# Self attention of a decoder on eight cores: compact transposed probabilities, row-tiled attended products, pairwise query layout, interleaved scores

## The diff under test

The probabilities are transposed into a buffer a quarter as large: `probsT` loses its axis of four, one transpose over 128 partitions takes the place of four over 32, and GpSimd's clearing of `probsT` is gone. The attended product of a tile, one product of 128 rows by 256 columns, becomes four of 32 rows by 64 columns, each into a bank of its own, for half of the tiles at a time; the results are copied out by ScalarE and VectorE and no longer by ScalarE alone. The queries are stored with two neighbouring positions side by side (written by two ScalarE instructions a head in place of one), and the attended rows `oT` with the positions innermost, so that the projection reads each head's 128 columns as one run. Half of the token transposes move behind the queries, the scores are issued between them and the folding of `m_heads`, and each half's two output tiles share a bank, a signal and an addition. Declarations that only change their place are left out below, and `fold_bias`, which holds the products of `crow` as before.

```diff
     SCALE = 1.0 / HD**0.5
...
+    qk = m.sb("queries", [D, S // 2, B, H, 2])
+    spread = m.sb("spread", [P, HT, 2, 2, BALL])
+    oT = qk[:, :, :, :, :].rearrange("d s b h e -> d (s b h e)").rearrange("d (b h s) -> d b h s", b=B, h=H)
...
-    probsT = m.sb("probsT", [P, U, HT, 4, 2 * Q])
...
+    probsT = m.sb("probsT", [P, U, HT, 2 * Q])
...
+    psum_bank = [ps_o[:, n, :] for n in range(4)] + [ps_s[0][:, :], ps_s[1][:, :], ps_x[0][:, :], ps_x[1][:, :]]
+    o_banks = [[(0, 1, 2, 3), (4, 5, 6, 7)], [(1, 2, 3, 4), (5, 6, 7, 0)]]
+    y_bank = [0, 1]
+    ACT_O = [[4, 2], [4, 2]]
     def place(h):
...
+    def o_view(u, half, k):
+        at = P * u + PP * IN * half
+        return oT[:, :, :, at : at + PP * IN].rearrange("d b h (i k e) -> d k (b h) i e", k=PP // 2, e=2)[:, k, :, :, :]
+    def o_bank(u, half, k):
+        return psum_bank[o_banks[u][half][k]].rearrange("d (i e q) -> d q i e", e=2, q=Q)
     OWN_TILES = 5
...
             normalise(pool, n, range(OWN_TILES, CT), xn_pool)
-        pool.wait_ge(q_mm, H)
-        for u in range(U):
-            pool.memset(probsT[:, u, :, :, :], 0.0).then_inc(zeroed, 1)
     @block.tensor
...
-            turn(2 * n)
-            turn(2 * n + 1)
+            if n >= 2:
+                turn(2 * n - 4)
+                turn(2 * n - 3)
         w.wait(pe, "sa_vp")
         wvT, wp, bv, bp = w["sa_wvT"], w["sa_wp"], w["sa_bv"], w["sa_bp"]
-        for n, h in enumerate(heads):
-            r, c = HD * (h % 2), h // 2
-            bank, at = place(h)
...
+        def fold_values(n):
+            for i in range(4 * n, 4 * n + 4):
+                h = heads[i]
+                r, c = HD * (h % 2), h // 2
+                at_bank, at = place(h)
+                mm = pe.matmul(ps_o[:, at_bank, P * at : P * at + P], wvT[r : r + HD, c, :], wp[r : r + HD, c, :], start=True, stop=True)
+            mm.then_inc(m_mm, 1)
...
+        def scores(u, some):
+            for i in some:
                 for k in range(4):
                     for e in range(2):
-                        s, i_all = PP * (HT * u + i) + 2 * k + e, HT * u + i
+                        s2, i_all = PP // 2 * (HT * u + i) + k, HT * u + i
                         mm = pe.matmul(ps_s[u][Q * k : Q * k + Q, BALL * (2 * i + e) : BALL * (2 * i + e) + BALL],
-                                       qk[:, s, :, :].rearrange("d b h -> d (b h)"),
+                                       qk[:, s2, :, :, e].rearrange("d b h -> d (b h)"),
                                        xallT[:, i_all, BALL * (2 * k + e) : BALL * (2 * k + e) + BALL],
                                        start=True, stop=True, skip_group_check=True)
-            mm.then_inc(scored, 1)
-        pe.wait_ge(m_ready, 4)
-        pe.wait_ge(crow_ready, 1)
-        for u in range(U):
-            pe.wait_ge(probsT_ready, u + 1)
-            for j in range(NSTEP):
...
-                                   probsT[:, u, 2 * j + g, :, :].rearrange("p k q -> p (k q)"), start=True, stop=True)
-                mm.then_inc(attended, 1)
+            return mm
+        pe.wait_ge(q_ready, H)
+        pe.wait_ge(xallT_ready, NTURN // 2)
+        for n in range(4):
+            turn(4 + n)
+            scores(0, range(4 * n, 4 * n + 2))
+            fold_values(n)
+            mm = scores(0, range(4 * n + 2, 4 * n + 4))
+        mm.then_inc(scored, 1)
+        pe.wait_ge(xallT_ready, NTURN)
+        scores(1, range(HT - 2))
+        fold_bias()
+        scores(1, range(HT - 2, HT)).then_inc(scored, 1)
...
+        def attend(u, half):
+            if u == 0 and half == 0:
+                pe.wait_ge(m_ready, 4)
+            elif u == 0:
+                pe.wait_ge(soft, 6 + 2)
+                pe.wait_ge(crow_ready, 1)
+            elif half == 0:
+                pe.wait_ge(o_copied, sum(ACT_O[0]))
+                pe.wait_ge(o_copied_dve, 8 - sum(ACT_O[0]))
+            else:
+                pe.wait_ge(x_out, B)
+            if half == 0:
+                pe.wait_ge(probsT_ready, u + 1)
+            for i in range(IN):
+                for k in range(4):
+                    rows, i_u = slice(2 * BALL * k, 2 * BALL * k + 2 * BALL), IN * half + i
+                    mm = pe.matmul(psum_bank[o_banks[u][half][k]][:, 2 * Q * i : 2 * Q * i + 2 * Q], xall[rows, HT * u + i_u, :],
+                                   probsT[rows, u, i_u, :], start=True, stop=True)
+            mm.then_inc(attended, 1)
+        def project(u):
+            pe.wait_ge(crow_ready, 1)
+            pe.wait_ge(o_copied, sum(map(sum, ACT_O[: u + 1])))
+            pe.wait_ge(o_copied_dve, 8 * (u + 1) - sum(map(sum, ACT_O[: u + 1])))
             for b in range(B):
-                if b == 0:
-                    pe.wait_ge(o_copied, NSTEP * (u + 1))
-                t = B * u + b
-                if t >= 2:
...
-                    pe.wait_ge(x_out, t - 1)
-                y = ps_x[t % 2][:, 0:D]
+                y = psum_bank[y_bank[u]][:, D * b : D * b + D]
                 pe.matmul(y, one[:, :], crow[:, :], start=True, stop=False)
                 for n, h in enumerate(heads):
-                    bank, at = place(h)
-                    mm = pe.matmul(y, oT[:, P * u : P * u + P, b, h], mh[:, bank, at, :], start=False, stop=(n == H - 1))
-                mm.then_inc(projected, 1)
+                    at_bank, at = place(h)
+                    mm = pe.matmul(y, oT[:, b, h, P * u : P * u + P], mh[:, at_bank, at, :],
+                                   start=False, stop=(n == H - 1))
+            mm.then_inc(projected, 1)
+        for u in range(U):
+            attend(u, 0)
+            attend(u, 1)
+            project(u)
     @block.scalar
...
             act.wait_ge(q_mm, n + 1)
-            act.activation(qk[:, :, :, h].rearrange("d (u s) b -> d u b s", u=U),
-                           ps_s[n % 2][:, :].rearrange("d (u b s) -> d u b s", u=U, b=B), ACT.Identity,
-                           bias=qbias[:, h : h + 1]).then_inc(q_ready, 1)
+            src = ps_s[n % 2][:, :].rearrange("d (u b s e) -> d u b s e", u=U, b=B, e=2)
+            for u in range(U):
+                op = act.activation(qk[:, S // 4 * u : S // 4 * u + S // 4, :, h, :].rearrange("d s b e -> d b s e"), src[:, u, :, :, :],
+                                    ACT.Identity, bias=qbias[:, h : h + 1])
+            op.then_inc(q_ready, 1)
+        def copy_turned(j):
+            act.wait_ge(xn_turned, j + 1)
+            act.activation(xallT[:, 4 * j : 4 * j + 4, :], ps_x[j % 2][:, :].rearrange("p (i t) -> p i t", t=P),
...
+        def soften(u):
+            act.wait_ge(soft, 6 * u + 2)
+            act.activation(probs[:, :, :], shifted[:, :, :], ACT.Exp, scale=SCALE).then_inc(exp_ready, 1)
...
                 all_norm[n + 1].invert(act)
-            for j in (2 * n, 2 * n + 1):
-                act.wait_ge(xn_turned, j + 1)
-                act.activation(xallT[:, 4 * j : 4 * j + 4, :], ps_x[j % 2][:, :].rearrange("p (i t) -> p i t", t=P),
-                               ACT.Copy).then_inc(xallT_ready, 1)
+            if n >= 2:
+                copy_turned(2 * n - 4)
+                copy_turned(2 * n - 3)
         for n in range(4):
-            act.wait_ge(m_mm, n + 1)
-            act.activation(mh[:, n, :, :], ps_o[:, n, :].rearrange("p (c d) -> p c d", d=D), ACT.Copy).then_inc(m_ready, 1)
+            copy_turned(4 + n)
+            copy_values(n)
+        soften(0)
         act.wait_ge(crow_mm, 1)
         act.activation(crow[:, :], ps_x[0][0:1, 0:D], ACT.Copy).then_inc(crow_ready, 1)
-        for u in range(U):
-            act.wait_ge(soft, 6 * u + 2)
-            act.activation(probs[:, :, :], shifted[:, :, :], ACT.Exp, scale=SCALE).then_inc(exp_ready, 1)
-        for n in range(U * NSTEP):
-            act.wait_ge(attended, n + 1)
-            act.activation(oT[:, 2 * PP * n : 2 * PP * n + 2 * PP, :, :].rearrange("d s b h -> d (s b h)"), ps_o[:, n % 4, :],
-                           ACT.Copy).then_inc(o_copied, 1)
+        def copy_o(u, half):
+            act.wait_ge(attended, 2 * u + half + 1)
+            for k in range(ACT_O[u][half]):
+                act.activation(o_view(u, half, k), o_bank(u, half, k), ACT.Copy).then_inc(o_copied, 1)
+        copy_o(0, 0)
+        soften(1)
+        copy_o(0, 1)
+        copy_o(1, 0)
+        copy_o(1, 1)
         take_logs(act)
...
+        def softmax(u):
             dve.wait_ge(scored, u + 1)
...
                 dve.tensor_tensor(spread[:, :, e, e, :], pick(probs[:, :, :]),
                                   pick(bcast(rinv[:, :], BALL, 2)), ALU.mult).then_inc(soft, 1)
             dve.wait_ge(soft, 6 * u + 6)
-            dve.wait_ge(zeroed, 3 + u)
-            for k in range(4):
-                rows = slice(Q * k, Q * k + Q)
-                op = dve.transpose(probsT[rows, u, :, k, :].rearrange("p i (e q) -> p i e q", e=2),
-                                   spread[rows, :, :, :, :].rearrange("p i e f t -> p i e (f t)"))
-            op.then_inc(probsT_ready, 1)
```

(105 more changed lines are left out.)

## What the kernel has to compute

```python
s, b, _ = inputs.shape                       # 16, 256, 128
kv = inputs @ Wkv + bkv
k, v = jnp.split(kv, 2, axis=-1)
q = inputs @ Wq + bq                         # q, k, v: (s, b, 16 heads, 64)
attn = jnp.einsum('sbhd,tbhd->bhst', q, k) * SCALE
attn = jax.nn.softmax(attn, axis=-1)
attn_vec = jnp.einsum('bhst,tbhd->sbhd', attn, v)
return attn_vec.reshape(s, b, H * HD) @ Wp + bp
```

## Where the time went without the edit

| what | us |
|---|---|
| time, median of 3 executions (335.9 to 349.56) | 336.31 |
| span of the profiled execution, slowest core (core 1) | 333.6 |
| spans of the eight cores | 319.0 to 333.6 |
| TensorE busy in the whole span | 274.2 (82%) |
| self attention: from the start to the last output tile's addition | 0 to 113.6 |
| queries (L52, L430) and transposes of the tokens | 18.7 to 42.6 |
| scores (L382), with gaps of up to 4.26 in which nothing is waited for | 46.15 to 61.21 |
| index operations of VectorE between 37.9 and 40.8, each | 0.28 to 0.56 |
| first half: attended (L397), projection (L407, L410) | 64.28 to 74.3, 74.98 to 90.3 |
| second half: attended, projection | 90.17 to 97.2, 97.93 to 113.3 |

### Profiler output for the unedited kernel

How to read it: one execution, slowest core, us unless ns; L and a number is a source line. 1 busy time by engine, 2 the same in 40 slices (tenths; PEclk the granted TensorE clock), 3 DMA queues, 4 the chain that set the end, 5 groups by cost and what they waited for, 6 DMA issues and landing times. The chain is left out here.

```text
span 333.6 us, 4803 instructions; the slowest of 8 cores (319.0 to 333.6 us)
## 1 busy us (share of the span) xinstructions
PE 274.2 (82%) x1796; PEld 212.1 (64%) x1796; DVE 206.9 (62%) x507; ACT 128.0 (38%) x256; POOL 59.6 (18%) x54
## 2 busy tenths in 40 slices
PE   1796874499999848999599999398799957999983
PEld 0774564479979834778488888255577743458641
DVE  3468799898000384962565555369677653687485
ACT  2369930150050027864332222187844431134110
POOL 1025460000000282423000000020444200042000
PEclk9999995579997878999789999578888885888856
DMA  6999790000000000000000000000000000000000
GB/s 153 298 242 322 200 301 13 2 2 0 0 2 0 1 0 0 2 0 2 0 0 2 0 1 2 0 1 0 3 0 1 0 2 0 0 0 2 0 17 17
DMA packets 8393, 13.23 MB, mean 40 GB/s; under 512 B 3497, under 2 KB 5938, under 8 KB 7986
## 3 DMA queue, kind: packets, MB, share of 16 engines
q1 hardware_dynamic: 8370, 12.93, 13.5%
HBM read 12.66 MB, written 0.26 MB: 39 GB/s over the span
## 5 line engine op out<-in xcount | busy, mean ns | idle before, releaser
L410 PE MATMUL sa_ps_x<-sa_m_heads,sa_queries 128*128 128x128 f32 x128 | 29.2, 391 | 0.0
L410 PEld LDWEIGHTS sa_ps_x<-sa_m_heads,sa_queries 128*128 128x128 f32 x128 | 28.4, 312 | 0.5
L1020 ACT ACTIVATE ge_silu_g<-ge_ps_g 128x512 f32<-128x512 f32 x18 | 10.8, 598 | 26.2 <-PE ge_ps_g L52 26.1
L397 PE MATMUL sa_ps_o<-sa_probsT,sa_x_all 128*128 128x256 f32 x64 | 17.1, 434 | 3.1 <-DVE sa_probsT L522 3.1
L52 PE MATMUL sa_ps_s<-sa_xnT,sa_a_halves 128*128 128x512 f32 x48 | 15.7, 452 | 4.2 <-ACT sa_queries L430 4.0
L453 ACT ACTIVATE sa_queries<-sa_ps_o 128x512 f32<-128x512 f32 x16 | 9.6, 597 | 22.1 <-PE sa_ps_o L397 22.0
L1097 DVE TENSOR_TENSOR ge_hT<-ge_silu_g,ge_ps_u 128x512 f32<-128x512 f32 x18 | 12.4, 688 | 8.8 <-PE ge_ps_u L52 5.4
L430 ACT ACTIVATE sa_queries<-sa_ps_s,sa_q_bias 128x512 f32<-128x512 f32 x16 | 17.2, 1171 | 1.5 <-PE sa_ps_s L52 1.3
L992 PEld LDWEIGHTS ge_ps_y<-g_w_ge_wd,ge_hT 128*128 128x128 f32 x144 | 17.3, 191 | 0.6
L397 PEld LDWEIGHTS sa_ps_o<-sa_probsT,sa_x_all 128*128 128x128 f32 x64 | 14.1, 223 | 5.5 <-issue 3.1
L52 PE MATMUL ge_ps_g<-ge_xT_halves,ge_wg_halves 128*128 128x512 f32 x54 | 17.4, 433 | 0.0
(11 more groups left out here) (353 smaller groups left out, 645.1 us busy)
## 6 DMA issues: line engine op xcount, KB each, us to landing
sa_x_all<-in_x_all SPq DMA_DIRECT2D x4, 512.0 KB, 11.2
g_w_ge_wg<-in_ge_wg SPq DMA_DIRECT2D x1, 1152.0 KB, 9.5
g_w_ge_wu<-in_ge_wu SPq DMA_DIRECT2D x1, 1152.0 KB, 12.4
g_w_ge_wd<-in_ge_wd SPq DMA_DIRECT2D x1, 1152.0 KB, 14.7
sa_wqT<-in_sa_wqT SPq DMA_DIRECT2D x1, 512.0 KB, 6.2
sa_wkT<-in_sa_wkT SPq DMA_DIRECT2D x1, 512.0 KB, 7.5
g_w_sa_wvT<-in_sa_wvT SPq DMA_DIRECT2D x1, 512.0 KB
g_w_sa_wp<-in_sa_wp SPq DMA_DIRECT2D x1, 512.0 KB
```

The costliest lines, as they stand in the source:

```text
L397: mm = pe.matmul(ps_o[:, n % 4, 256 * g : 256 * g + 256], xall[:, 2 * n + g, :], probsT[:, u, 2 * j + g, :, :].rearrange("p k q -> p (k q) ...
L410: mm = pe.matmul(y, oT[:, P * u : P * u + P, b, h], mh[:, bank, at, :], start=False, stop=(n == H - 1))
L1020: act.activation(sg[:, n % 2, :], ps_u[n % 2][0][:, :], ACT.Silu).then_inc(silu_ready, 1)
```

## A guess before measuring

The prediction took TensorE to bound the stage from the first attended product to its end, the projection being the largest part. Savings of 13.8 + 3 + 4 = 20.8 us off 336.3 gave 315.5 us, range 308 to 324.

## Measured

The edit saved 4.6% of the run time.

The kernel after takes 321.73 us (median of 4 executions, 320.33 to 323.65) where the kernel before takes 336.21: the ratio is 0.954, with a 95% interval of 0.941 to 0.968. The profiled execution took 323.65 us, its slowest core 321.9. The forecast of 315.5 us was 6 us too low, and the time lies inside its range.

The account below looks back on a forecast made before the run.

Parts of the forecast that it names:

- The step that failed: Projection: with attended rows loaded as one run, passes fall from 228 to 120 ns, 29.2 to 15.4 us, saving 13.8 us.
- Attended products and copies, 3 us forecast: Attended products, 17.1 us: 32-row tiles take 4 to 5 us a half, uncovered copies 2 to 3; 3 us saved.
- The early part, 4 us forecast: Before the attended products: transposes fall from 4.99 to 1.25 us, VectorE free 6.4 us sooner; 4 of 10 us counted.
- The sum: Whole kernel: savings of 13.8, 3 and 4 us make 20.8 off 336.3, giving 315.5 us; later stages unchanged.
- The other side: Projection: loads cost 220 ns whatever the stride, no 13.8 us gain, about 331 us; chances 0.05 within 2%, 0.02 slower.

## Looking back

### Why the prediction held in direction and missed 6 us

**Main cause: the layout of the attended rows that the projection loads.** The prediction said that the projection's passes took 228 ns because the stationary operand was read 32 elements apart, and would take 120 as one run. That was right, at the full clock. The whole change took the kernel from 336.2 to 321.7 us. With this layout alone put into the kernel before, the kernel took 323.5 us, 0.962 of the time before (0.952 to 0.972), and the stage ended 13.9 us sooner, by what the projection lost, 29.2 to 15.4 us. With the layout alone taken out of the changed kernel it took 335.8 us, as before the change. The Trainium skill says in "SBUF — State Buffer", section "Door 1: The DMA port swizzle", that consecutive accesses run at full rate while they fall into one line of 16 bytes, four fp32 elements, and that each step to a new line costs. Elements 128 bytes apart change the line every time, and the traces agree in direction: 228 ns against 120. No run here has a smaller gap, so that the line of 16 bytes is the reason is not shown; that the layout is the cause is.

**The step that failed: "at 120 ns the projection takes 15.4 us, so 13.8 us go".** It took 21.1 us on the slowest core and 18.74 on the mean of eight, so 8.1 and 10.4 us went. The price of 120 ns belongs to the full clock, and the prediction gave the clock no term. A tile is the projection's 32 passes for 128 output rows. The strided one took 7.3 us a tile at either clock, the compact one takes 3.84 at 2.4 GHz and up to 6.8 with most of the tile at 1.2. The new order leaves TensorE idle for 1.6 to 5.4 us ahead of each projection, and the clock was at half for part or most of the first tile in 12 of 16 cases (two projections on eight cores). In 11 of them it had been full in the attended products just ahead; in one, ahead of the slowest core's first projection, it was low since the scores, and the wait is not the cause. With those waits filled with unused products, no tile was slow, the projection took 15.4 us and the kernel 316.1, 0.944 of the time before, against 0.954 of the changed kernel. The intervals of the two overlap (0.933 to 0.956 and 0.941 to 0.968), so that part rests on the timelines. The new layout in the old order, with 0.69 us of idle time ahead of each projection, had no slow tile either.

**Attended products and copies, 3 us forecast.** On the mean they gave 3.0: 0.64 in the first half (from 10.11 to 9.47 us between the first attended product and the projection) and 2.32 in the second (from 7.60 to 5.28 between the two projections). At the full clock 64 passes of 32 rows take 2.0 us, 31 ns each, so both groups of a half take 3.8 us where the old products took 7.07; in the first half the gain is lost again, because VectorE copies two banks only after the second softmax, as the prediction had feared: the projection waited 5.2 us. With all four of those copies on ScalarE the projection started after 7.9 us and not 9.5.

One reading behind this term was wrong: that in the kernel before the copies held back the first half's attended products, 10.02 us for the second half's 7.07. It was the clock. In the kernel before, core 1 (passes begun in 1 us in brackets, then the clock), and a copy on ScalarE that was idle until TensorE had finished its bank:

```profile
66.00:67.00 1.00, 1.00 (x4) 0.50 0.00 0
...
71.00:72.00 1.00, 1.00 (x7) 1.00 0.00 0
```

```profile
71.74 0.60 ACT L453 ACTIVATE sa_queries<-sa_ps_o 128x512 f32<-128x512 f32 x1 [0.27 <-PE sa_ps_o L397]
```

The passes began 427 ns apart until 70 us, where the clock was 0.50, and 216 ns apart behind it and in the whole second half. On the eight cores the first half took 8.55 to 10.18 us, the longer the low clock reached into it. So the low clock was there to be priced before the change, and that this term came out as forecast is in part luck.

**The early part, 4 us forecast, gave 2.2.** The prediction counted 4 of 10 us for the single transpose and for a VectorE that is free 6.4 us sooner. The transpose takes 1.25 us for 4.99, and the index operation 0.29 for 6.76, as said. But VectorE then stood idle for 6.2 to 8.6 us until the scores came: the 6.4 us were not on the path. On the mean the scores begin at 38.7 us and not at 44.6, and yet end at 60.6 and not at 59.4, since their instructions come late (shown at the end). The attended products now start as the last score ends, where they waited 3.3 us for the softmax and the transposes. With the later stages' weights held back they started 3.8 us sooner on cores 4 to 7, 1.5 to 3.9 by the scatter of the other kernels.

**The sum.** 10.4, 3.0 and 2.2 make 15.6; the stage's end moved by 15.0 on the mean, as the products of the constant row and the last addition now take longer. The whole time moved by 14.5, where 20.8 were forecast. What the change adds besides the layout (32-row products, one transpose, earlier scores) gains 5.2 us by the mean of the timelines and gives 3.4 back in the clock of the projection, and 0.7 in smaller items: the stage ends at 96.5 us against 97.6 with the layout alone, a difference no larger than what the same early part scatters between runs.

**The other side**, that a load of 128 columns costs 220 ns whatever its stride, fell: 3.84 us for 32 passes. (By its own terms it would have given 332.3 us, 336.3 less the 4 of the early part, and not 331.)

### What to carry to other kernels

Where a product takes twice the time of its like elsewhere in the same kernel, compare how the stationary operand lies in memory before anything else, and let the copy out of PSUM pay for the order. A stage that was bound by operand reads hides a low clock (the strided tiles took 7.3 us at either level); once it is freed, price it at the clock that its waits leave, and count the waits that the new order opens. Read the granted clock beside a row before its length is put down to a wait: four buffers and a copy that waits for TensorE held nothing here. A vector engine that comes free sooner is worth nothing while its producer is late.

### What the runs showed of the hardware

- The strided pass cost 228 ns at both clocks (7.28 us a tile with the clock at 0.50 for half of it), the compact one 120 ns at 1.00. A pass of 128 rows by 256 columns took 216 ns at 1.00 and 427 at 0.50.
- A wait as short as 1.56 us stood before a fall of the clock to 0.50 on four of eight cores of the same run, and on the others not. On core 0 the clock then stood at 0.50 from 90 to 96 us, while TensorE worked without a pause.
- Score instructions came in blocks (256 small products, 512 passes in the records): runs of 128 passes and their 128 loads began 3.73 us apart (52.06, 55.79 and 59.52 us in the kernel before), and the page of the kernel after lists the instruction queue with 16 transfers of 0.26 MB in all, 16 KB each. The Trainium skill says in "Runtime: NRT & Kernel Launch", section "Instruction fetch mechanics", that instructions are refilled in blocks of 16 KiB, 256 instructions; the traces agree. They also show that this stream of products of 16 columns outruns the refill: in the kernel before, each of the 24 gaps of more than 0.9 us in the scores of the eight cores ended 1.3 to 1.55 us after a transfer of 16 KB on the instruction queue had landed, in the kernel after each of 16 ended 1.2 to 1.6 us after one. On core 1 of the kernel before two of these transfers stand in the columns on the right, 16 GB/s in their microsecond:

```profile
53.00:54.00 1.00, 1.00 (x73) 0.50 0.08 16
54.00:55.00 1.00, 0.01 (x1) 0.50 0.00 0
...
56.00:57.00 1.00, 1.00 (x90) 0.50 0.08 16
```

  On core 4 of the kernel after the transfer behind a gap of 2.55 us began at 46.5 us, as the weight loads ran out; with the later stages' weights held back its like began at 41.0, and that gap was gone.
- On ScalarE a copy of 512 elements took 0.60 us written in runs, 0.63 to 0.68 in pairs and 1.06 to 1.07 as single elements 128 bytes apart (four in a row overlap, to 0.54 and 0.91 us each). The query copies before the change, also single elements 128 bytes apart, took 1.17; what makes them longer still is open.
